# ScalarE's emptied pieces of the next row move from the ring of score banks to the two slots of maxima

**Profile.** The page is one execution under the profiler, slowest core; times in us unless marked ns, Lnnn a source line. Parts: engine busy times, 40 slices in busy tenths (PEclk is TensorE's granted clock), DMA queues, the critical chain, the costliest instruction groups (busy, mean ns, idle before and its releaser), DMA issues.

```text
span 1342.1 us, 31375 instructions
## 1 busy us (share of the span) xinstructions
PE 1281.3 (95%) x12608; PEld 379.4 (28%) x12608; DVE 1243.2 (93%) x1304; ACT 1172.4 (87%) x2223; POOL 244.7 (18%) x371
## 2 busy tenths in 40 slices
PE   2799999999999999999999999999999999999997
PEld 1222222332222322232222232233222232222223
DVE  6899999999999999999999999999999999999980
ACT  3179998989999899899999989898999989999996
POOL 4052004204301003301321100320430100000010
PEclk8599999999999999999999999999999999999999
DMA  6333223333223233223243222333322333222100
GB/s 174 67 84 80 45 53 68 79 61 77 71 52 62 55 63 71 74 53 61 63 86 61 63 56 50 67 81 61 76 71 53 62 56 61 62 61 63 28 4 17
DMA packets 70805, 85.57 MB, mean 64 GB/s; under 512 B 23844, under 2 KB 42148, under 8 KB 70660
## 3 DMA queue, kind: packets, MB, share of 16 engines
q1 hardware_dynamic: 64960, 69.38, 25.0%
q0 software_dynamic: 4016, 12.98, 3.3%
q10 hardware_dynamic: 1684, 1.20, 0.3%
HBM read 66.21 MB, written 14.68 MB: 60 GB/s over the span
## 4 chain that ended last, share of the span: by engine, by line
PE 79%; DVE 15%; issue 3%; DMA 1%; ACT 1%; POOL 1%; SPq 0%; POOLq 0%; ACTq 0%; DVEq 0%
PE psum L863 36%; PE psum L843 22%; PE psum L828 15%; DVE neg_max L1134 13%; PE psum L738 2%; PE psum L872 1%; PE psum L743 1%; PE psum L768 1%; DMA x_all<-in_x 1%; PE psum L788 1%; ACT p_exp L678 1%; DMA max_q<-q_parts 0%; PE psum L774 0%; DVE bn_st L948 0%; DVE ug L1074 0%
## 5 line engine op out<-in xcount | busy, mean ns | idle before, releaser
L1134 DVE TENSOR_REDUCE neg_max<-psum 128x1 f32<-128x1024 f32 x1024 | 1178.2, 1218 | 44.7 <-PE psum L828 40.5
L678 ACT ACTIVATE p_exp<-psum 128x512 f32<-128x512 f32 x2048 | 1097.6, 598 | 101.2 <-PE psum L843 56.4
L863 PE MATMUL psum<-p_exp,v_now 128*32 128x256 f32 (+1 forms) x7936 | 648.1, 398 | 5.8 <-issue 4.0
L828 PE MATMUL psum<-max_k,max_q 48*128 48x512 bf16 x2048 | 409.3, 384 | 25.9 <-DVE neg_max L1134 18.4
L843 PE MATMUL psum<-exp_q,exp_k 50*128 50x512 bf16 x2048 | 420.0, 387 | 3.2 <-ACT p_exp L678 2.8
L863 PEld LDWEIGHTS psum<-p_exp,v_now 128*32 128x32 f32 x7936 | 156.5, 108 | 389.8 <-ACT p_exp L678 337.0
L843 PEld LDWEIGHTS psum<-exp_q,exp_k 50*128 50x128 bf16 x2048 | 111.0, 92 | 438.3 <-ACT p_exp L678 369.8
L828 PEld LDWEIGHTS psum<-max_k,max_q 48*128 48x128 bf16 x2048 | 103.1, 94 | 62.2 <-DVE neg_max L1134 42.2
L521 POOL CAST max_rows<-neg_max 128x16 bf16<-128x16 f32 x64 | 12.7, 199 | 480.4 <-DVE neg_max L1134 480.4
L529 POOL TENSOR_TENSOR ctx_all<-heads_sb,sum_inv 128x128 f32<-128x128 f32 x64 | 25.6, 423 | 225.2 <-DVE sum_inv L1141 225.1
L461 POOL COPY v_now<-v_all 128x256 f32<-128x256 f32 x32 | 12.8, 400 | 273.4 <-PE psum L863 273.4
(11 more groups left out here) (102 smaller groups left out, 352.6 us busy)
## 6 DMA issues: line engine op xcount, KB each, us to landing
max_q<-q_parts SPq DMA_DIRECT2D x62, 192.0 KB
max_q<-q_parts SPq DMA_DIRECT2D x62, 128.0 KB
max_k<-k_parts SPq DMA_DIRECT2D x64, 96.0 KB
exp_q<-q_parts SPq DMA_DIRECT2D x64, 96.0 KB
exp_k<-k_parts SPq DMA_DIRECT2D x64, 96.0 KB
max_k<-k_parts SPq DMA_DIRECT2D x64, 64.0 KB
max_q<-q_parts SPq DMA_DIRECT2D x64, 64.0 KB
exp_q<-q_parts SPq DMA_DIRECT2D x64, 64.0 KB
```

The lines of the kernel that those rows point to most:

```text
L678: nc.scalar.activation(p_exp[:, s % 2, j, :], score_bank("score", J * s + j), ACT.Exp, scale=SCALE).then_inc(exp_done, 1)
L828: mm = nc.tensor.matmul(dst[:, c * HQ:(c + 1) * HQ], max_q[64 * c:64 * c + KR, mg % 2, 2 * p + h, q0:q0 + 128], max_k[64 * c:64 * c + KR, ...
L863: last = nc.tensor.matmul(pv_bank[32 * j:32 * j + 32, cols], v_rows, p_exp[:, q % 2, j, cols], start=opens, stop=(half == 1 and t == T - 1 ...
L1134: nc.vector.tensor_reduce(neg_max[:, mu % 2, col:col + 1], max_slot("max", n), AX.X, ALU.max, negate=True).then_inc(ring_free, 1)
```

**Starting point.**

| what | value |
|---|---|
| time, median of 3 runs | 1343.3 us (1342.45 to 1343.35) |
| profiled execution | 1343.88 us, span 1342.1 us |
| TensorE matmul busy | 1281.3 us, 95% |
| VectorE busy | 1243.2 us, 93% |
| ScalarE busy | 1172.4 us, 87% |
| GpSimd busy | 244.7 us, 18% |
| mean granted TensorE clock | 0.982 |

**Task.**

```python
xn = _layernorm(x)                                   # x: (4, 1024, 128) fp32
# branch 1: q, k, v = xn @ Wq, xn @ Wk, xn @ Wv
probs = softmax(einsum('bsnd,btnd->bnst', q4, k4) * scale)
a_dot = einsum('bnst,btnd->bsnd', probs, v4)
a_mem = (elu(q) @ memory) / (elu(q) @ memory_norm)
out1 = a_dot * (1 - w) + a_mem * w
# branch 2: q, k, v = _svd_moe(xn, ..., top_idx, gates)
attn = softmax(einsum('bhsd,bhtd->bhst', q, k))
ctx = einsum('bhst,bhtd->bhsd', attn, v)
out2 = _svd_moe(ctx, ...)
return x + out1 + out2
```

**Modification.** The pieces that ScalarE empties take the first 512 columns of a slot of maxima, between the two maxima of their step, and no score bank. The order of the instructions on each engine stays; what changes is the bank and the semaphore that TensorE waits on. In the slots' rotation, the piece waits until the second maximum of the step before was reduced; the second maximum of its own step waits until the first was reduced; the first maximum of the next step waits for ScalarE's emptying.

```diff
         score_ring, slot_ring = [], []
         for s in range(FIRST, LAST):
             u, kt = s // T, s % T
-            if has_max(s):
-                slot_ring += [("max", 2 * (s + LEAD)), ("max", 2 * (s + LEAD) + 1)]
+            for h in range(2):
+                if has_max(s):
+                    slot_ring.append(("max", 2 * (s + LEAD) + h))
+                if h == 0 and kt == act_step(u) and placed(A_ROW, u):
+                    slot_ring.append(("act", u))
...
                 if j == 1 and kt == K_HEADS and turns_heads(u):
                     score_ring.append(("heads", u))
-                if j == 1 and kt == act_step(u) and placed(A_ROW, u):
-                    score_ring.append(("task", u))
...
-                            empty_turned(part, r, score_bank("task", u))
+                            empty_turned(part, r, max_slot("act", u)[:, 0:512])
                         else:
-                            empty(name, part, r, score_bank("task", u))
+                            empty(name, part, r, max_slot("act", u)[:, 0:512])
...
                     if name == "score":
                         pe.wait_ge(exp_done, n + 1)
-                    elif name == "task":
-                        taken(*placed(A_ROW, n))
...
                     if name == "max":
                         pe.wait_ge(ring_free, n + 1)
+                    elif name == "act":
+                        taken(*placed(A_ROW, n))
...
                     if kt == act_step(u) and placed(A_ROW, u):
-                        score_bank_free("task", u)
-                        prepare(*placed(A_ROW, u), score_bank("task", u))
+                        slot_free("act", u)
+                        prepare(*placed(A_ROW, u), max_slot("act", u)[:, 0:512])
```

**Outcome.** Change in run time: +1.9%.

| kernel | median | lowest to highest | ratio to before, 95% interval |
|---|---|---|---|
| before (timed beside the changed kernel) | 1342.88 us | 1341.68 to 1343.35 | |
| changed | 1367.99 us | 1366.57 to 1371.0 | 1.019, 1.0177 to 1.0202 |

A forecast was written before the change was run, and what follows sets the result against it. The prediction took VectorE to bound the loop and added delays at pieces in last steps and step 1, 27 x 0.8 + 21 x 0.3 = 28 us, forecasting 1371 us, range 1353 to 1382.

The forecast's parts named there:

- the prices of the two places: Delays behind pieces in last steps and in step 1: 27 x 0.8 + 21 x 0.3 = 28 us.
- VectorE bounds the loop: In the loop, VectorE's reductions are busy 1178.2 of 1342.1 us; a later tile with VectorE out of work adds time.
- A piece in a last step starts about 0.8 us later: At 27 pieces in units' last steps, waiting for the second reduction makes VectorE's gap 0.39 to about 1.2 us.
- A piece in step 1 starts 0.3 us later: At 21 pieces in step 1 of units, VectorE's gap grows from 0.29 to about 0.6 us.
- The freed score bank counts for nothing: A score ring no longer held by a piece lies off the path that sets the end; nothing counted.
- The way to the other side: At most pieces the slot is already free and ScalarE waits some 0.1 us less: about 1338 us; faster 0.05.

**Why the prediction was right.**

The measured 1367.99 us lies 3 us below the predicted 1371 and inside its range. The direction and the mechanism held; that the size came so close is in part luck, because the prices of the two places were off in opposite directions.

**What set the time.** The main cause is the wait of the ScalarE pieces for a slot of maxima, that is, for the second reduction of the step before. The kernel before with this wait alone added, and the pieces still in their score banks, took 1367.82 us against 1343.03, the changed kernel 1367.99. TensorE stands still, in program order, until VectorE has reduced the tile that holds the slot, and everything behind the piece comes late. The other two waits of the new rotation (the second tile of maxima of a step waits for the first one's reduction, the first tile of the next step for ScalarE's emptying), added alone, cost 13.0 us. Yet they add next to nothing here, because at all but three pieces of the changed kernel the piece's own wait has already put the next tile behind the reduction it would wait for.

**VectorE bounds the loop, so its gaps are the price.** That was the first step of the prediction, and as a way to reckon it held: VectorE's waits for tiles grew by 26.2 us, the span by 25.2, while its busy time stayed within 1 us. That VectorE alone is the bound is not shown. TensorE's matmul time stayed the same too (1281.3 and 1281.4 us), so its idle time grew by 25.1 us, and its waits for VectorE ahead of the 48 pieces, all new, sum to 23.5 us (us in total, times, longest us):

```profile
PE psum L739 <- DVE neg_max L1135: 10.9, 24, 0.7
PE psum L744 <- DVE neg_max L1135: 5.3, 12, 0.7
PE psum L781 <- DVE neg_max L1135: 3.9, 6, 0.7
PE psum L732 <- DVE neg_max L1135: 3.4, 6, 0.7
```

The pages' chain of work that ended last, followed back from the last instruction, ran mostly through TensorE in the kernel before (first line), and through both engines alike in the changed kernel (second line):

```profile
PE 79%; DVE 15%; issue 3%; DMA 1%; ACT 1%; POOL 1%; SPq 0%; POOLq 0%; ACTq 0%; DVEq 0%
DVE 47%; PE 46%; issue 3%; DMA 1%; POOL 1%; ACT 1%; SPq 0%; POOLq 0%; DVEq 0%; ACTq 0%
```

So the two engines run nearly level and wait for each other, and these runs do not tell which of them is the bound.

**A piece in a last step starts about 0.8 us later, and VectorE's gap grows from 0.39 to about 1.2 us.** At the piece that was read the gap became 1.20 us. As a price of all 27 pieces 0.8 us was too much: with only these pieces moved the kernel rose by 18.7 us, 0.69 a piece, where 21.6 had been forecast. Read one by one in the two traces, the gaps behind these pieces grew by 17.9 us, 0.66 a piece. The piece read was a q matrix; the others are not all like it. At another q matrix of the same row the gap before was already 0.56 us, and grew to the same 1.20. At the piece of four transposes shown here VectorE had no gap before, since such a piece is short (0.66 us against 1.12) and the next tile came in time, so a part of the delay was taken up by slack. In the changed kernel the gap behind it is 0.73 us (the piece before and after, and the timeline of VectorE before and after):

```profile
466.25 0.66 PE L731 MATMUL psum<-ident,xn 128*128 128x128 f32 x4
476.24 0.66 PE L732 MATMUL psum<-ident,xn 128*128 128x128 f32 x4 [0.74 <-DVE neg_max L1135]
...
465.79 5.76 DVE L1134 TENSOR_REDUCE neg_max<-psum 128x1 f32<-128x1024 f32 x5
...
472.70 4.61 DVE L1135 TENSOR_REDUCE neg_max<-psum 128x1 f32<-128x1024 f32 x4
478.04 1.23 DVE L1135 TENSOR_REDUCE neg_max<-psum 128x1 f32<-128x1024 f32 x1 [0.73 <-PE psum L829]
```

And at the one matrix piece of a row beside which VectorE has other work (the scaling of the expert factors, L1074 before and L1075 now, in the same step) the gap grew from nothing to 0.42 us (two lines of before, then the changed kernel):

```profile
550.49 0.95 DVE L1074 TENSOR_SCALAR ug<-u_sb,gs 128x128 f32<-128x128 f32 x2
551.37 5.74 DVE L1134 TENSOR_REDUCE neg_max<-psum 128x1 f32<-128x1024 f32 x5
...
560.09 0.48 DVE L1075 TENSOR_SCALAR ug<-u_sb,gs 128x128 f32<-128x128 f32 x2
560.23 1.13 PE L739 MATMUL psum<-xnt,w_a 128*128 128x512 f32 x2 [0.74 <-DVE neg_max L1135]
...
562.51 2.36 DVE L1135 TENSOR_REDUCE neg_max<-psum 128x1 f32<-128x1024 f32 x2 [0.42 <-PE psum L829]
```

This is not all that the delay costs there. With only the pieces in last steps moved, VectorE's gap at the piece that follows, a v matrix in step 1 that kept its score bank, grew too, from nothing (it lies in the five reductions from 551.37 above) to 0.36 us:

```profile
562.14 1.23 DVE L1148 TENSOR_REDUCE neg_max<-psum 128x1 f32<-128x1024 f32 x1 [0.36 <-PE psum L839]
```

The rest of the delay came out one piece later. Three such places in the loop make 1.1 us, and with the 17.9 us that is 19.0, close to the 18.7 measured. With only the pieces in step 1 moved, and in the changed kernel, the gap at this v matrix is 0.66 us by its own wait, whether or not the piece ahead of it was late. So these 1.1 us are lost only where the pieces in last steps move alone.

**A piece in step 1 starts 0.3 us later.** At the piece that was read the gap grew from 0.29 to 0.57 us. With only these 21 pieces moved the kernel rose by 7.5 us, 0.36 a piece, where 6.3 had been forecast. At most of them the gap grew by 0.28 to 0.30 us, but at the three v matrices just spoken of it grew by 0.66 us, from nothing, and at two pieces of turned context by 0.49. The errors of the two places have opposite signs (21.6 for 18.7, 6.3 for 7.5), which is why the sum is off by only 3 us: 28 forecast, 25.1 measured.

**The freed score bank counts for nothing.** This held as well: with the piece's wait added and the bank still held, the time was the same. Beside the changed kernel, VectorE's gaps were then longer by 1.3 us in sum behind 45 pieces and shorter by 0.8 us behind the other three.

**The way to the other side** (VectorE ahead at most pieces, so that the slot is already free) did not come: in the changed kernel TensorE waited for VectorE ahead of all 48 pieces (24, 12, 6 and 6 times in the list above).

**What to carry to other kernels.**

Before a tile is moved to another rotation of buffers, look up which reader frees its new place and when that reader is done relative to the instruction's old start: the difference is a stall of the whole in-order engine. Where the two engines run as level as here, most of it is lost: a piece in a last step that started 0.8 us later cost 0.69 us on average. Prices of several new waits do not add up; one of them can hide the others (here 24.8 and 13.0 us alone, 25.1 together), so test each one alone. And one piece read from a timeline prices its own kind only: take one of every kind of piece before the price is multiplied by the count.

**What the runs showed that was not expected.**

The two waits of the maxima behind a piece (for the first tile's reduction and for ScalarE's emptying), added alone, were expected to cost 6 us and cost 13.0. Handing a slot from VectorE to TensorE and back, with nothing else for VectorE to do, shows as a gap of 0.58 us (reduction ends 511.95, matmul starts 512.10, next reduction 512.53), of which the tile's two matmuls take 0.39.
